# Attention: rows stacked by part and parity, maxima in PSUM, wide products in five chunks

**Profiler page.** The page is one execution under the profiler, slowest core; times in us unless marked ns, Lnnn a source line. Parts: engine busy times, 40 slices in busy tenths (PEclk is TensorE's granted clock), DMA queues, the critical chain, the costliest instruction groups (busy, mean ns, idle before and its releaser), DMA issues. The chain is left out here.

```text
span 1408.9 us, 30947 instructions
## 1 busy us (share of the span) xinstructions
PE 1088.6 (77%) x10352; PEld 989.6 (70%) x10352; DVE 817.0 (58%) x2631; ACT 632.0 (45%) x1311; POOL 451.4 (32%) x581
## 2 busy tenths in 40 slices
PE   5738888888886663999999967871099999999970
PEld 5627777777775663777777756761089999999970
DVE  5465567777764787477777756671344444444426
ACT  0131556565653123467677641121066566566530
POOL 6625455666530002222222203574012222222220
PEclk9958888888885875899999986565599999999995
DMA  9923766655550433765677614441678888888839
GB/s 274 147 81 88 150 146 133 141 125 103 121 124 15 126 93 92 142 142 125 148 142 135 134 27 124 133 124 50 152 211 240 243 242 233 243 241 240 241 97 289
DMA packets 170831, 213.33 MB, mean 151 GB/s; under 512 B 41722, under 2 KB 137082, under 8 KB 170556
## 3 DMA queue, kind: packets, MB, share of 16 engines
q1 hardware_dynamic: 158044, 191.36, 54.7%
q0 software_dynamic: 9024, 18.53, 4.9%
q10 hardware_dynamic: 3616, 1.55, 0.6%
HBM read 144.22 MB, written 55.34 MB: 142 GB/s over the span
## 5 line engine op out<-in xcount | busy, mean ns | idle before, releaser
L706 DVE TENSOR_REDUCE qkv_w_nm<-qkv_w_s_ps 69x6 f32<-69x414 f32 x256 | 147.1, 575 | 178.6 <-PE qkv_w_s_ps L818 176.8
L818 PE MATMUL qkv_w_s_ps<-qkv_w_ks,qkv_w_qs 96*69 96x140 f32 x1536 | 167.8, 250 | 29.9 <-DMA qkv_w_ks<-parts_scratch 29.3
L1645 PE MATMUL moe_down<-moe_w,moe_ht 128*128 128x192 f32 x1008 | 170.6, 326 | 0.0
L818 PEld LDWEIGHTS qkv_w_s_ps<-qkv_w_ks,qkv_w_qs 96*69 96x69 f32 x1536 | 134.7, 155 | 47.4 <-DMA qkv_w_ks<-parts_scratch 29.0
L607 ACT ACTIVATE qkv_w_qs<-qkv_w_mt_ps,qkv_w_parity 24x414 fp32r<-24x414 f32 x256 | 139.0, 590 | 62.9 <-PE qkv_w_mt_ps L842 57.3
L1532 POOL DMA_INDIRECT y_scratch<-moe_y,moe_place x84 | 80.8, 962 | 268.7 <-DVE moe_y L1599 251.6
L1645 PEld LDWEIGHTS moe_down<-moe_w,moe_ht 128*128 128x128 f32 x1008 | 162.8, 190 | 0.0
L1564 ACT ACTIVATE moe_ht<-moe_up,moe_b 128x256 f32<-128x256 f32 x252 | 105.2, 471 | 110.3 <-PE moe_up L1636 108.0
L851 PE MATMUL qkv_w_st_ps<-qkv_w_qs,qkv_w_ks 128*69 128x140 f32 x768 | 107.5, 253 | 38.4 <-ACT qkv_w_qs L607 35.1
L624 ACT ACTIVATE qkv_w_pt<-qkv_w_st_ps 69x414 f32<-69x414 f32 x256 | 128.5, 512 | 9.2 <-PE qkv_w_st_ps L851 6.1
L1579 DVE TENSOR_TENSOR moe_lo<-moe_raw,moe_hi 128x768 fp32r<-128x768 f32 x42 | 40.2, 958 | 158.7 <-ACT moe_hi L1546 158.7
(11 more groups left out here) (231 smaller groups left out, 2686.0 us busy)
## 6 DMA issues: line engine op xcount, KB each, us to landing
moe_w<-w2T_dram SPq DMA_DIRECT2D x42, 576.0 KB, 4.0
qkv_w_qs<-parts_scratch SPq DMA_DIRECT2D x192, 105.0 KB, 4.1
qkv_w_ks<-parts_scratch SPq DMA_DIRECT2D x192, 105.0 KB, 4.2
moe_raw<-w1T_dram SPq DMA_DIRECT2D x42, 384.0 KB
moe_raw<-w1T_dram SPq DMA_DIRECT2D x84, 192.0 KB
parts_scratch<-qkv_w_high SPq DMA_DIRECT2D x32, 420.0 KB, 2.5
parts_scratch<-qkv_w_low SPq DMA_DIRECT2D x32, 420.0 KB, 2.7
moe_xr<-queue_scratch SPq DMA_DIRECT2D x42, 193.0 KB, 2.6
```

What stands on the lines that cost most here:

```text
L706: dve.tensor_reduce(nm[b2][:, 6 * half:6 * half + 6], s_ps[half][0:SEQ, 0:6 * PITCH].rearrange("p (h t) -> p h t", t=PITCH)[:, :, 0:SEQ], ...
L818: mm = pe.matmul(s_ps[half][0:SEQ, PITCH * j:PITCH * j + 2 * PITCH], qs[k][0:PARTS, p, x, PITCH * b:PITCH * b + SEQ], ks_all[k][0:PARTS, a ...
L1645: mm = pe.matmul(down[j % 2][:, 0:C], ht[k][:, s, P * j:P * j + P], w2[t % 3][:, s, :], start=(s == 0), stop=(s == 5))
```

**Timings so far.**

| what | value |
|---|---|
| median of 3 runs | 1405.88 us (1401.46 to 1415.14) |
| profiled execution, its own time | 1410.85 us |
| its span in the trace | 1408.9 us |
| TensorE (PE) busy | 1088.6 us, 77% |
| VectorE (DVE) busy | 817.0 us, 58% |
| ScalarE (ACT) busy | 632.0 us, 45% |
| GpSimd (POOL) busy | 451.4 us, 32% |
| mean granted clock of TensorE | 0.844 |

**Task.**

```python
qkv = jnp.einsum('bnc,dc->bnd', x, w_qkv) + b_qkv          # 64 x 69 x 576
q, k, v = qkv.reshape(b, n, 3, 12, 16).transpose(2, 0, 3, 1, 4)
q = q * cos + _rotate_half(q) * sin                        # first layer only
k = k * cos + _rotate_half(k) * sin
attn = jnp.einsum('bhqd,bhkd->bhqk', q, k) * scale
attn = jax.nn.softmax(attn, axis=-1)
out = jnp.einsum('bhqk,bhkd->bhqd', attn, v)
```

**Patch.** The layout of `qs` changes from pair, parity to parity, pair, so that each row of a stacking transfer is one contiguous run, and the keys of one stacked part come in one transfer and no longer in two: nine transfers for a chunk, where there were twelve. The maxima `nm` live in a PSUM bank and the turned ones come out on partitions 96 to 119. GpSimd makes the three differences after the three high parts. VectorE exchanges halves one step earlier. The wide products stand in five chunks, eight each, and no longer in all chunks, four each.

```diff
--- before.py
+++ after.py
@@ -391,7 +391,7 @@
 VALUE_AT = {0: 0, 4: 1, 5: 2, 6: 3}
 QK_AT = {1: 0, 2: 1, 3: 2}
 X_AT = 7
-WIDE_AT_ONCE = 4
+STEADY_AT = ((0, 2), (1, 1), (4, 1), (8, 1), (12, 1))
 PITCH = SEQ + 1
 WIDE = CHUNK_B * PITCH
 PAIRS = HEADS // 2
@@ -426,7 +426,7 @@
         hi = [m.sb(f"hi{k}", [P, 3 * C], F32R) for k in range(3)]
         lo = m.sb("lo", [P, 3 * C], F32R)
         low_row = m.sb("low_row", [P, 1])
-        parity = m.sb("parity", [2 * HEADS, 2])
+        parity = m.sb("parity", [P, 2])
         one_rows = m.sb("one_rows", [P, WIDE])
         xh = [m.sb(f"xh{k}", [P, 2, WIDE], F32R) for k in range(2)]
         xl = [m.sb(f"xl{k}", [P, 2, WIDE], F32R) for k in range(2)]
@@ -434,12 +434,11 @@
         high = m.sb("high", [P, 3, WIDE], F32R)
         low = m.sb("low", [P, 3, WIDE], F32R)
 
-        qs = [m.sb(f"qs{k}", [P, PAIRS, 2, WIDE], F32R) for k in range(3)]
+        qs = [m.sb(f"qs{k}", [P, 2, PAIRS, WIDE], F32R) for k in range(3)]
         ks_all = [m.sb(f"ks{k}", [P, PAIRS * WIDE + PITCH], F32R) for k in range(3)]
         ks = [x[:, 0:PAIRS * WIDE].rearrange("p (a t) -> p a t", t=WIDE) for x in ks_all]
         vp = [m.sb(f"vp{k}", [SEQ, CHUNK_B, HEADS, 2 * HD]) for k in range(2)]
         pt = [m.sb(f"pt{k}", [SEQ, 6, SEQ]) for k in range(4)]
-        nm = [m.sb(f"nm{k}", [SEQ, HEADS]) for k in range(2)]
         ms = [m.sb(f"ms{k}", [SEQ, 2, HEADS], F32R) for k in range(2)]
         pick = m.sb("pick", [P, PAIRS])
         ident = m.sb("ident", [P, P])
@@ -455,6 +454,7 @@
         st_ps = [m.psum(f"st_ps{k}", [P, 512]) for k in range(2)]
         proj_ps = m.psum("proj_ps", [P, 512])
         mt_ps = m.psum("mt_ps", [P, 512])
+        nm = [mt_ps[0:SEQ, PITCH * (k + 2):PITCH * (k + 2) + HEADS] for k in range(2)]
         o_ps = [m.psum(f"o_ps{k}", [P, 512]) for k in range(2)]
 
         w_in, const_in, const_done = m.sem("w_in"), m.sem("const_in"), m.sem("const_done")
@@ -473,7 +473,7 @@
         turn_done, rec_done, scale_done, norm_done = (m.sem(x) for x in ("turn_done", "rec_done", "scale_done", "norm_done"))
         N_WEIGHTS = 5 + (2 if bias_name else 0)
         N_CONST = 3 + (2 if rope else 0)
-        N_STACK = 16 * 12
+        N_STACK = 16 * 9
 
         def proj_place(n):
 
@@ -502,7 +502,7 @@
                     for row in (CB, CB + 1):
                         sp.dma_start(raw[2][row:row + 1, :], d[bias_name].rearrange("(a n) -> a n", a=1)).then_inc(w_in, 16)
                 sp.dma_start(pick[:, :], d["pick"]).then_inc(const_in, 16)
-                sp.dma_start(parity[:, :], d["parity"]).then_inc(const_in, 16)
+                sp.dma_start(parity[PARTS:PARTS + 2 * HEADS, :], d["parity"]).then_inc(const_in, 16)
                 sp.dma_start(ident[:, :], d["ident"]).then_inc(const_in, 16)
                 if rope:
                     sp.dma_start(cos[:, :], d["cos"]).then_inc(const_in, 16)
@@ -513,16 +513,17 @@
 
                     sp.dma_start(parts_d[c % 2, n], part[:, :, :].bitcast(F32).rearrange("p n t -> p (n t)")).then_inc(parts_out[n], 16)
 
-                def to_stack(c, n, a, r):
+                def to_queries(c, n, r):
 
                     for x in range(2):
-                        at, src = 48 * x + HD * r, CB * a + 32 * x
-                        if a == 0:
-                            dst = qs[c % 3][at:at + HD, :, x, :]
-                        else:
-                            dst = ks[c % 3][at:at + HD, :, :]
-                        sp.dma_start(dst.bitcast(F32),
-                                     parts_d[c % 2, n, src:src + 2 * HD].rearrange("(e y) (n t) -> e (y n) t", y=2, t=WIDE)).then_inc(stack_in[c % 3], 16)
+                        at = 2 * HD * r + HD * x
+                        sp.dma_start(qs[c % 3][at:at + HD, x, :, :].rearrange("p a t -> p (a t)").bitcast(F32),
+                                     parts_d[c % 2, n, 32 * x:32 * x + 32].rearrange("(e y) w -> e (y w)", y=2)).then_inc(stack_in[c % 3], 16)
+
+                def to_keys(c, n, r):
+
+                    sp.dma_start(ks_all[c % 3][2 * HD * r:2 * HD * r + 2 * HD, 0:PAIRS * WIDE].bitcast(F32),
+                                 parts_d[c % 2, n, CB:P].rearrange("(e y) w -> e (y w)", y=2)).then_inc(stack_in[c % 3], 16)
 
                 for c in range(CHUNKS):
                     sp.wait_ge(high_done, 3 * c + 3)
@@ -536,13 +537,13 @@
                     else:
                         sp.wait_ge(st_done, 8 * (c - 2))
                     sp.wait_ge(parts_out[0], 16 * (c + 1))
-                    to_stack(c, 0, 0, 0)
-                    to_stack(c, 0, 1, 0)
-                    to_stack(c, 0, 0, 1)
-                    to_stack(c, 0, 1, 2)
+                    to_queries(c, 0, 0)
+                    to_keys(c, 0, 0)
+                    to_queries(c, 0, 1)
+                    to_keys(c, 0, 2)
                     sp.wait_ge(parts_out[1], 16 * (c + 1))
-                    to_stack(c, 1, 0, 2)
-                    to_stack(c, 1, 1, 1)
+                    to_queries(c, 1, 2)
+                    to_keys(c, 1, 1)
                     if rows and c < GROUPS:
                         sp.dma_start(rows[1][:, 4 * c:4 * c + 4, :],
                                      rows[0][512 * c:512 * c + 512, :].rearrange("(t p) c -> p t c", p=P)).then_inc(rows_in, 16)
@@ -604,9 +605,9 @@
                     else:
                         act.wait_ge(stack_zero[c], 1)
                     for x in range(2):
-                        act.activation(qs[c % 3][PARTS:PARTS + 2 * HEADS, :, x, PITCH * b:PITCH * b + SEQ],
-                                       mt_ps[0:2 * HEADS, 0:SEQ].unsqueeze(1).to_broadcast([2 * HEADS, PAIRS, SEQ]),
-                                       ACT.Copy, scale=parity[:, x:x + 1]).then_inc(mt_out, 1)
+                        act.activation(qs[c % 3][PARTS:PARTS + 2 * HEADS, x, :, PITCH * b:PITCH * b + SEQ],
+                                       mt_ps[PARTS:PARTS + 2 * HEADS, 0:SEQ].unsqueeze(1).to_broadcast([2 * HEADS, PAIRS, SEQ]),
+                                       ACT.Copy, scale=parity[PARTS:PARTS + 2 * HEADS, x:x + 1]).then_inc(mt_out, 1)
 
                 x_high(2)
                 max_rows(0)
@@ -646,8 +647,9 @@
                             pool.wait_ge(rope_done, 3 * c + j + 1)
                         after(pool, parts_out[0], 16 * c)
                         pool.tensor_copy(high[:, j, :], qk[:, j, :]).then_inc(high_done, 1)
+                    after(pool, parts_out[1], 16 * c)
+                    for j in range(3):
                         pool.wait_ge(high_done, 3 * c + j + 1)
-                        after(pool, parts_out[1], 16 * c)
                         pool.tensor_tensor(low[:, j, :], qk[:, j, :], high[:, j, :].bitcast(F32), ALU.subtract).then_inc(low_done, 1)
 
             @block.vector
@@ -710,7 +712,7 @@
                 def split_high(b_no):
                     dve.wait_ge(max_done, 2 * b_no + 2)
                     after(dve, mt_done, b_no - 1)
-                    dve.tensor_tensor(ms[b_no % 2][:, 0, :], nm[b_no % 2][:, :], nm[b_no % 2][:, :], ALU.max).then_inc(msplit, 1)
+                    dve.tensor_copy(ms[b_no % 2][:, 0, :], nm[b_no % 2][:, :]).then_inc(msplit, 1)
 
                 def split_low(b_no):
                     dve.wait_ge(msplit, 2 * b_no + 1)
@@ -769,8 +771,8 @@
                             inverse(b_no - 1)
                         if s == X_AT and c + 3 < CHUNKS:
                             x_low(c + 3)
-                        if rope and s - 1 in QK_AT and c + 2 < CHUNKS:
-                            swap_halves(c + 2, QK_AT[s - 1])
+                        if rope and s in QK_AT and c + 2 < CHUNKS:
+                            swap_halves(c + 2, QK_AT[s])
 
                 scale(BATCH - 2)
                 turn_back(BATCH - 2)
@@ -815,7 +817,7 @@
                     for j in range(6):
                         p, x = 3 * half + j // 2, j % 2
                         at = WIDE * p + PITCH * b
-                        mm = pe.matmul(s_ps[half][0:SEQ, PITCH * j:PITCH * j + 2 * PITCH], qs[k][0:PARTS, p, x, PITCH * b:PITCH * b + SEQ],
+                        mm = pe.matmul(s_ps[half][0:SEQ, PITCH * j:PITCH * j + 2 * PITCH], qs[k][0:PARTS, x, p, PITCH * b:PITCH * b + SEQ],
                                        ks_all[k][0:PARTS, at:at + 2 * PITCH], start=True, stop=True)
                     mm.then_inc(s_done, 1)
 
@@ -839,8 +841,8 @@
                 def turned_max(b_no):
                     after(pe, mt_out, 2 * b_no)
                     pe.wait_ge(msplit, 2 * b_no + 2)
-                    pe.transpose(mt_ps[0:2 * HEADS, 0:SEQ], ms[b_no % 2][:, :, :].rearrange("p j h -> p (j h)").bitcast(F32),
-                                 ident[0:SEQ, 0:SEQ]).then_inc(mt_done, 1)
+                    pe.matmul(mt_ps[PARTS:PARTS + 2 * HEADS, 0:SEQ], ms[b_no % 2][:, :, :].rearrange("p j h -> p (j h)").bitcast(F32),
```

(15 more changed lines are left out.)

**Effect.** New time over old: 0.9676, so faster.

The kernel after took 1359.47 us (median of 4 runs, 1359.34 to 1366.66), the kernel before in the same comparison 1405.3 us (4 runs, 1401.46 to 1415.14): a ratio of 0.9676 with a 95% interval of 0.9618 to 0.9735, so 46 us faster. The span of the profiled execution went from 1408.9 to 1357.3 us.

The account below looks back on a forecast made before the run. It took the first attention pass to be held by TensorE's wait for stacked rows and the lower clock after it. Sum: 1405.9 - 32 (first pass) - 4 (wide products) + 4 (maxima) = 1374 us, 8 times in 10 between 1350 and 1398.

Parts of the forecast that it names:

- faster, 1374 us, because the wait for the stacks and the low clock behind it go: Whole kernel: 1374 us from 1405.9, mostly as TensorE's 29.3 us wait before first-layer scores shrinks; 0.80 chance of faster.
- up to 38 us from the first layer, 32 counted: First attention pass: 14 chunks at 2.7 us each if most of the wait goes and the clock stays up; 32 counted.
- about 2 us off the issuing, since three transfers of 0.55 to 0.6 us go: Stacking transfers of a chunk: nine instead of twelve take about 2 us off an issuing of 7.8 us.
- Contiguous rows may land sooner: Stacking transfers: long contiguous rows may land sooner too; no size given.
- 1.6 us from the differences put last and about 1 us from the earlier exchange: Rotation on GpSimd: high parts leave before two subtractions of 0.78 us; exchanging halves one step sooner may give about 1 us.
- about 1440 us if the clock needs the regular wide products: Attention passes: second slows to 18 us a chunk, first keeps its pace, about 1440 us; slower had chance 0.08.
- 4 us from fewer wide products, 4 us back through the maxima: Wide products: 4 us counted off the second pass; maxima in PSUM and plain matmul: 0.03 us for each of 128 batches back.

**Why the prediction was right, and where its sum was off.**

**The main cause.** In the first attention layer each chunk's stacked rows came too late, so that TensorE stood still in about every second chunk for 2.7 to 4.6 us and then ran at half its clock, for about 9 us behind four of these waits and 4 to 23 us behind the rest. The change shortened the chain from the first rotation to the last stacking transfer issued from 22.3 to 15.7 us. With the two parts that shorten it (nine transfers for twelve; GpSimd's differences put last and the halves exchanged one step earlier), and without the rest of the change, the kernel took 1358.66 us against 1401.61 (ratio 0.9686); the whole change has 0.9676. The first layer, from its first turned maximum to its last (one for each of 64 batches), went from 299.4 to 250.6 us with these two parts, and to 249.7 us with the whole; its waits for stacks went from 25.5 us to none with the two parts and to 2.6 with the whole.

**Forecast: faster, 1374 us, because the wait for the stacks and the low clock behind it go.** Right in mechanism and inside the range (1350 to 1398); 14.5 us too high.

**Forecast: up to 38 us from the first layer, 32 counted.** This is the term that was too small; it measured 49.7 us, as lengths in one trace of each kernel. Two steps made it small. The pace was read from a stretch inside the layer (18.4 us for a chunk, counted as 2.7 us over the second layer, where 18.4 less 15.6 is 2.8, for 14 chunks); from the first turned maximum to the last it was 299.4 us for 63 steps of a batch, 19.0 us a chunk, and the layer's start and end had waits too. And six of the 38 us were held back in case waits stayed; only 3.5 us of 29.3 did.

**Forecast: about 2 us off the issuing, since three transfers of 0.55 to 0.6 us go.** It was 3.5 us: in eight chunks of the first layer nine took 4.3 us in the mean (4.0 to 4.7), where twelve had taken 7.8 us in seven chunks (6.9 to 8.9). The three that went are keys, of 0.53 us each (1.05 for two), so by themselves 1.6 us. The others became cheaper to issue: a pair of query transfers took 0.88 us for 1.19, and one key transfer of twice the rows 0.42, once a partition's row was given as one run in place of six. "Contiguous rows may land sooner" was wrong: the median from issue to landing went from 4.1 to 4.4 us for queries and from 4.2 to 5.1 us for the keys, whose transfers are twice as large.

**Forecast: 1.6 us from the differences put last and about 1 us from the earlier exchange.** It was 3.2 us or more: GpSimd went from its first rotation to the copy out in 8.6 us for 11.8 to 12.5.

The two pieces are not a sum in time. Either alone, about 3 us of a chain of 22, was worth much of the whole: the differences last with the earlier exchange took 34.5 us off the kernel, the nine transfers 35.5, and both took 43. The wait need not be gone for most of the loss to go: with one piece alone, waits of 0.2 to 2.3 us were left in the first layer (7.9 and 8.7 us in all), the granted clock over it was 0.97 and 0.99 for 0.84, and it was 9.3 and 10.4 us longer than with both. A late stack that hardly costs the clock costs little more than its own microseconds.

**Forecast of the other side: about 1440 us if the clock needs the regular wide products.** It did not. With the wide products in five chunks as the only edit the granted clock of the first layer stayed where it was (0.86 for 0.85), and the second layer went faster, from 250.4 to 240.0 us. The clock fell where TensorE stood still: with the wait filled by products without use it stayed at 1.00. The Trainium skill ("TensorE: Matmul & The Clock Gate", section "Loop structure matters more than you think") shows a loop with a long wait for a DMA before each of its matmuls as the one that runs at the lower clock; the trace agrees, with 0.50 from 312 to 320 us behind a single wait of 3.31 us.

**Forecast: 4 us from fewer wide products, 4 us back through the maxima.** Right in the sum; what each was is known only roughly. Fewer wide products alone took 10.4 us off the second layer (250.4 to 240.0 us), part of which may be the clock (granted 1.00 for 0.74 in the layer's first 20 us); put on top of the shorter chain they took 4.7 us off it (247.7 to 243.0). The maxima in PSUM and their plain matmul took 5.7 us of that layer back (243.0 to 248.7 us between the kernel with all else and the whole change). Each of these is a difference of single traces, and the second layer of the kernel before, its code unchanged, varied by 2.4 us among three. In the first layer the signs turn: with all but the maxima a chunk without a wait lasts 14.8 us, stacks are late again by 0.9 to 2.4 us, and the layer takes 264.6 us, where the whole change takes 249.7. That the maxima's cost helps there because it slows TensorE to the chain's pace fits these numbers (15.1 us from rotation to rotation in its shorter chunks), but it was not tried by itself, nor was the new place of the maxima apart from the matmul that turns them.

**What stays open** is how much of the first layer's loss was the clock and how much the wait. An estimate comes from sums over single traces. In the kernel before, TensorE stood 25.5 us for stacks between the layer's first and last turned maximum; with the chain shortened by both pieces it did not, and the layer was 48.8 us shorter. That leaves about 23 us for the slower work at the lower clock (0.84 granted over the layer). Two runs that only fill the waits with products without use fit. With 12 more of them in each of seven chunks the layer took 279.4 us; its 250.6 us with the shorter chain, 6.9 us of waits left and 84 products (20.0 us, at 6.65 us for 28) make 277.5. With 24 more it took 293.8 us, and the same sum (2.9 us of waits left, 39.9 us of products) makes 293.4. But a slower layer also gives the chain more time, so the parts are not what either would have cost without the other, and the timed runs give less: with 12 more products the kernel's time fell by 0.64% only (0.25 to 1.02%), about 9 us, for 20 us of the layer in the trace.

**What to carry to other kernels.**

Where an engine waits for data of a coming stage, measure the chain that makes them, from its first instruction to the landing, against the time the schedule leaves for it; each piece of that chain counts, the issuing of transfers too, and cutting one piece can be worth more than its length if the wait also costs the clock (here some 3 us off a chain of 22 took 39 us off a layer with eight such waits). Read the pace of a stage from its first to its last instruction, not from a stretch in its middle. And after such a cut, do not expect a further gain from a faster TensorE: here, in the layer that is fed by the chain, it only made the same chain late again.

The Trainium skill ("DMA: Bandwidth & Descriptors", section "Rules for kernel authors") says that spreading transfers over several issuing engines does not help their bandwidth and saves issue time alone. Issue time was a part of what counted here (7.8 us of a chain of 22.3), so it might have been another way; no run here shows it.

**What the runs showed of the hardware.**

- The clock fell behind short waits too, and not by their length alone. With the chain shortened and the wide products in five chunks, a wait of 1.64 us was followed by six scores in 0.97 us, at half clock, and behind one of 0.88 us 0.50 was granted from 240 to 242 us. Behind waits of 1.30 us (kernel before) and 1.74 us (chain shortened on GpSimd's side alone) it stayed at 1.00.
- The first products behind a wait do not tell the clock: behind a wait of 2.29 us (chain shortened on GpSimd's side alone) six scores still took 0.61 us, and 0.50 was granted from 248 to 250 us, just after them.
- The time to issue a transfer depends on its shape: 1.19 us for two of 16 rows in six separate runs each, 1.05 us for two of 16 rows in six pieces that lie end to end, 0.88 us for two of 16 rows in one run each, 0.42 us for one of 32 rows in one run each.
- A float32 matmul that turns a 69 x 24 tile shows as two records of 0.22 us, the transpose of the same tile as one (128 and 64 a layer).
